# Graph kernel on one core: edge bookkeeping moved into the stage that makes the relation tables

## The edit

`setup`, `seg_weights`, `items` and `item_links` are no longer stages. The kernel begins with `last_edges`, which now also loads `x`, makes the identity matrix and packs the edges. All else of the four stages goes into `layer1_tables`: the edge counts, item lists and scans run on VectorE, the DMAs of it on GpSimd's queue, and the small matmuls and transposes on TensorE, each at a fixed step between two node tiles. ScalarE now copies both halves of each product (VectorE did one). The tables stage makes 49 tiles, no longer 50, and is unrolled. The relation weights are loaded at the end of `layer0`. The links are made there too. The new code is that of the old stages, moved, except for these parts:

```diff
-        setup(env)
-        seg_weights(env)
-        items(env)
...
-        item_links(env)
...
+                sp.wait_ge(fill, 3)
+                whole = FULLP * CH
+                for t, name in ((di, "dst"), (si, "src")):
+                    sp.dma_start(t[0:FULLP, :], A[name][0:whole].rearrange("(p f) -> p f", f=CH)).then_inc(el, 16)
+                    sp.dma_start(t[FULLP:FULLP + 1, 0:REST], A[name][whole:E].rearrange("(a f) -> a f", a=1))\
+                        .then_inc(el, 16)
+                for c in range(0, RT - 1, 12):
+                    sp.dma_start(X[:, c:c + 12, :], A["x"][c * P:(c + 12) * P, :].rearrange("(t p) d -> p t d", p=P))\
+                        .then_inc(xl, 16)
...
+                    .then_inc(kept, 16)
+                sp.wait_ge(packed, 1)
...
+                def pack():
+
+                    v.wait_ge(el, 64)
+                    chain(v.tensor_scalar(di, di, 13, None, ALU.logical_shift_left))
+                    v.tensor_tensor(di, di, si, ALU.bitwise_or).then_inc(packed, 1)
...
+                    if j == 6:
+                        pack()
...
+                sp.wait_ge(d.rows_ready, 2 * R)
+                for r in range(R):
+                    sp.dma_start(relation_weights(env)[:, :, r * D:(r + 1) * D],
+                                 A["L1_gnn_W_rel"][r, :, :].rearrange("(k p) o -> p k o", p=P)).then_inc(next_w, 16)
+                sp.wait_ge(next_w, 16 * R)
...
+STEP_COUNTS, STEP_RANKS, STEP_ITEMS = 10, 11, 13
+STEP_TOTALS, STEP_CARRIES = (18, 23, 29, 34), (19, 24, 30, 35)
+STEP_ROWS = 41
...
+                sp.wait_ge(padded, 3)
+                whole = FULLP * CH
+                for t, name in (("ends", "dst"), ("starts", "src"), ("kinds", "edge_type_8")):
+                    sp.dma_start(b[t][0:FULLP, :], A[name][0:whole].rearrange("(p f) -> p f", f=CH))\
+                        .then_inc(ends_in, 16)
+                    sp.dma_start(b[t][FULLP:FULLP + 1, 0:REST], A[name][whole:E].rearrange("(a f) -> a f", a=1))\
+                        .then_inc(ends_in, 16)
                 load_rows(sp, lb, [(bias[:, :], A["L1_gnn_bias"])])
...
+                for t in range(RT):
                     for s in range(2):
                         sp.wait_ge(out[s], t + 1)
-                        sp.dma_start(view[bass.ds(t * P, P), s * q * D:(s + 1) * q * D], o[:, s, :]).then_inc(st[s], 16)
+                        sp.dma_start(view[t * P:(t + 1) * P, s * q * D:(s + 1) * q * D], o[:, s, :]).then_inc(st[s], 16)
                 for s in range(2):
-                    sp.wait_ge(st[s], 16 * NT)
+                    sp.wait_ge(st[s], 16 * RT)
...
+                pool.wait_ge(fst, 1)
+                for t, name in (("dst", "dst_d"), ("src", "src_d"), ("rel", "rel_d")):
+                    pool.dma_start(scan_view(env[name]), b[t]).then_inc(put_e, 16)
+                pool.wait_ge(put_e, 48)
+                pool.wait_ge(cst, 5)
+                dst = env["dst_d"].rearrange("c e -> (c e)")
+                row = lambda a: a.rearrange("(a f) -> a f", a=1)
+                pool.dma_start(b["prv"][0:1, 1:CH], row(dst[0:CH - 1])).then_inc(near_in, 16)
+                pool.dma_start(b["prv"][1:P, :], dst[CH - 1:EP - 1].rearrange("(p f) -> p f", f=CH)).then_inc(near_in, 16)
+                pool.dma_start(b["nxt"][0:P - 1, :], dst[1:EP - CH + 1].rearrange("(p f) -> p f", f=CH))\
+                    .then_inc(near_in, 16)
+                pool.dma_start(b["nxt"][P - 1:P, 0:CH - 1], row(dst[EP - CH + 1:EP])).then_inc(near_in, 16)
+
...
+                pool.wait_ge(itc, 1)
+                for k in range(3):
+                    pool.dma_start(env["item_d"][k, :].rearrange("(g p) -> g p", p=P), itT[:, k, :]).then_inc(put_i, 16)
+                pool.wait_ge(put_i, 48)
+                with nc.allow_non_contiguous_dma("one value per item"):
+                    pool.dma_start(cf[:, :], env["item_d"][0, :].rearrange("(g p) -> p g", p=P)).then_inc(back, 16)
+                    pool.dma_start(tl[:, :], env["item_d"][1, :].rearrange("(g p) -> p g", p=P)).then_inc(back, 16)
+                for k in range(2):
+                    pool.dma_start(rrow[0:1, k, :], env["item_d"][k + 1:k + 2, :]).then_inc(back, 16)
+
+
+                pool.wait_ge(idx, 1)
+                for g in range(IG):
+                    for k, name in enumerate(("dst_d", "src_d", "rel_d")):
+                        pool.indirect_dma_start(out=erow[:, g, k, :], out_offset=None, in_=env[name][:, :],
+                                                in_offset=bass.IndirectOffsetOnAxis(ap=ci[:, g:g + 1], axis=0))\
...
+                pool.wait_ge(gat, 16 * 3 * IG)
...
+                pool.wait_ge(links, 2)
...
+                pool.wait_ge(fin, 1)
+                pool.dma_start(scan_view(env["wgt_d"]), b["eq"]).then_inc(put_w, 16)
+                pool.wait_ge(put_w, 16)
+                for g in range(IG):
+                    pool.indirect_dma_start(out=erow[:, g, 3, :], out_offset=None, in_=env["wgt_d"][:, :],
+                                            in_offset=bass.IndirectOffsetOnAxis(ap=ci[:, g:g + 1], axis=0))\
+                        .then_inc(gat_w, 16)
...
-                def body(t):
-                    v.wait_ge(mm[0], t + 1)
-                    wait(v, st[0], 16 * t)
-                    v.tensor_copy(o[:, 0, :], psO[0][:, :]).then_inc(out[0], 1)
...
+                v.wait_ge(ends_in, 96)
+                v.wait_ge(cst, 5)
+                df = b["dst"]
+                chain(v.tensor_copy(df, b["ends"]))
+                chain(v.tensor_copy(b["src"], b["starts"]))
+                chain(v.tensor_copy(b["kind"], b["kinds"]))
+                chain(v.scalar_tensor_tensor(out=b["rel"], in0=b["src"], scalar=float(R), in1=b["kind"],
+                                             op0=ALU.mult, op1=ALU.add))
+                v.sem_inc(fst, 1)
...
+                for t in range(1, NT):
+                    chain(v.tensor_scalar(b["hits"], df, float(min(t * P, N)), 0.0, ALU.is_lt, ALU.add,
+                                          accum_out=cnt[:, t:t + 1]))
+                v.sem_inc(cs, 1)
+                v.wait_ge(bs, 1)
...
+                v.wait_ge(itt, 1)
+                v.tensor_copy(itT[:, :, :], psi).then_inc(itc, 1)
+
+                v.wait_ge(near_in, 64)
+                chain(v.tensor_tensor(b["nst"], df, b["prv"], ALU.is_equal))
...
+                kinds(0)
+                tables()
+                seg_forward(v, chain, b, H)
+                seg_backward(v, chain, b, H)
+                take(0)
+                kinds(1)
+                seg_forward(v, chain, b, H)
+                item_links()
+                seg_backward(v, chain, b, H)
+                take(1)
+                chain(v.tensor_scalar(b["wsum"], b["wsum"], 1.0, None, ALU.max))
+                v.reciprocal(b["eq"], b["wsum"]).then_inc(fin, 1)
+                v.wait_ge(fin, 1)
+                for g in range(IG):
+                    v.wait_ge(tr, g + 1)
+                    s = slice(g * P, (g + 1) * P)
+                    ins = None
+                    for k, name in enumerate(("item_dst", "item_src", "item_rel", "item_wgt")):
+                        ins = v.tensor_copy(env[name][:, s], pt[g % 2][:, k, :])
+                    ins.then_inc(cp, 1)
+                v.wait_ge(cp, IG)
 
...
+                def aside(t):
+
+                    if t == STEP_COUNTS:
+                        pe.wait_ge(cst, 5)
+                        pe.wait_ge(cs, 1)
+                        pe.matmul(psb, ones[:, :], cnt[:, :], start=True, stop=True).then_inc(bs, 1)
+                    if t == STEP_RANKS:
...
+                    if t in STEP_TOTALS:
+                        pe.wait_ge(b["tot_ready"], STEP_TOTALS.index(t) + 1)
+                        for k in range(2):
+                            last = pe.transpose(b["psT"][:, k, :], b["tot"][:, k * H:(k + 1) * H], ident[:, :])
+                        last.then_inc(b["totT_ready"], 1)
+                    if t in STEP_CARRIES:
+                        n = STEP_CARRIES.index(t)
+                        pe.wait_ge(b["car_ready"], n + 1)
+                        pe.transpose(b["psC"], b["car"][:, n % 2:n % 2 + P], ident[0:H, 0:H]).then_inc(b["carT_ready"], 1)
+                    if STEP_ROWS <= t < STEP_ROWS + IG:
+                        g = t - STEP_ROWS
+                        if g == 0:
+                            pe.wait_ge(lows, 1)
+                            pe.wait_ge(gat_w, 16 * IG)
+                        wait(pe, cp, g - 1)
+                        for k in range(4):
+                            last = pe.transpose(pt[g % 2][:, k, :], erow[:, g, k, :], ident[:, :])
+                        last.then_inc(tr, 1)
+
+                transpose(0)
...
+                transpose(0)
+                for t in range(RT):
+                    if t + 1 < RT:
+                        transpose(t + 1)
+                    product(t, 0)
+                    product(t, 1)
```

(183 more changed lines are left out.)

591 lines of the change are left out of this document (115 added, 476 removed).

## The computation

```python
edge_index = jnp.stack([src, dst])
h = jnp.maximum(_layernorm(x), 0.0)
x = x + L0(h)      # agg[src] = h[dst], the last edge of a node wins; concat(h, agg) @ W.T + b
h = jnp.maximum(_layernorm(x), 0.0)
x = x + L1(h)      # seg = dst*8 + type: mean of h[src] per seg, @ W_rel[type], summed; root, gelu, norm
h = jnp.maximum(_layernorm(x), 0.0)
x = x + L2(h)      # attention over the edges, 4 heads: softmax by dst
h = jnp.maximum(_layernorm(x), 0.0)
x = x + L3(h)      # prelu(h @ W_pre), segment sum over the edges, W_post
```

## Where the time went without the edit

| | before |
|---|---|
| time, median of 3 runs | 4814.96 us (4812.89 to 4816.35) |
| the profiled execution, its time and its span | 4814.5 us, span 4812.7 us |
| mean granted TensorE clock | 0.794 of full speed |
| busy: TensorE, VectorE, ScalarE, GpSimd | 3296.0, 2986.6, 1190.9, 2757.9 us |
| bytes moved by DMA | 492.18 MB |

### Its profile

The page is one execution under the profiler, slowest core; times in us unless marked ns, Lnnn a source line. Parts: engine busy times, 40 slices in busy tenths (PEclk is TensorE's granted clock), DMA queues, the critical chain, the costliest instruction groups (busy, mean ns, idle before and its releaser), DMA issues. The chain is left out here.

```text
span 4812.7 us, 63885 instructions
## 1 busy us (share of the span) xinstructions
PE 3296.0 (68%) x10648; PEld 1875.3 (39%) x10649; DVE 2986.6 (62%) x7926; ACT 1190.9 (25%) x3593; POOL 2757.9 (57%) x2830
## 2 busy tenths in 40 slices
PE   0003189996777777773777777777648888888887
PEld 0002164443444434442444444444335444344433
DVE  5558661116666666664777777777784555555555
ACT  0000222222222222221555555555433000000000
POOL 0020430007777777774777777777403777777776
PEclk9999999997887887886666676666778776777777
DMA  2000323334333333333444444444202333333333
GB/s 79 18 23 6 99 60 140 148 149 114 112 110 110 112 111 111 112 111 95 125 125 125 124 121 125 125 125 125 71 4 92 110 112 110 111 111 110 111 110 99
DMA packets 209125, 492.18 MB, mean 102 GB/s; under 512 B 57542, under 2 KB 100364, under 8 KB 208990
## 3 DMA queue, kind: packets, MB, share of 16 engines
q0 software_dynamic: 131872, 362.21, 26.7%
q1 hardware_dynamic: 77118, 128.70, 7.6%
HBM read 408.72 MB, written 87.31 MB: 103 GB/s over the span
## 5 line engine op out<-in xcount | busy, mean ns | idle before, releaser
L1709 POOL DMA_INDIRECT Hh<-rel_t,a_r_idx x882 | 838.5, 951 | 627.0 <-ACT a_r_idx L1722 358.6
L1743 DVE TENSOR_TENSOR b_sums<-b_sums,a_ps 128x256 f32 x1764 | 742.0, 421 | 563.2 <-PE a_ps L1750 546.3
L1328 POOL DMA_INDIRECT Hh<-z_t,at_r_idx x882 | 935.9, 1061 | 270.2 <-issue 251.4
L1709 POOL DMA_INDIRECT a_G<-m_t,a_r_idx x882 | 835.5, 947 | 329.0 <-issue 244.9
L1750 PE MATMUL a_ps<-a_G,a_S 128*128 128x256 f32 x1764 | 808.6, 564 | 213.9 <-DVE a_S L1735 79.0
L1623 PE MATMUL at_ps<-at_gw,at_S 128*128 128x260 f32 x1764 | 828.7, 591 | 184.0 <-DVE b_sums L1458 133.7
L1750 PE MATMUL a_ps<-Hh,a_S 128*128 128x256 f32 x1764 | 706.9, 502 | 299.6 <-issue 119.0
L1750 PEld LDWEIGHTS a_ps<-a_G,a_S 128*128 128x128 f32 x1764 | 374.8, 258 | 617.7 <-DVE a_S L1735 294.8
L1750 PEld LDWEIGHTS a_ps<-Hh,a_S 128*128 128x128 f32 x1764 | 340.0, 231 | 614.8 <-issue 259.6
L1623 PEld LDWEIGHTS at_ps<-at_gw,at_S 128*128 128x128 f32 x1764 | 386.2, 271 | 370.9 <-issue 139.7
L1458 DVE TENSOR_TENSOR b_sums<-b_sums,at_ps 128x260 f32 x882 | 372.4, 422 | 103.8 <-DVE b_sums L1458 47.9
(11 more groups left out here) (353 smaller groups left out, 3564.1 us busy)
## 6 DMA issues: line engine op xcount, KB each, us to landing
rel_t<-t_o SPq DMA_DIRECT2D x100, 512.0 KB, 2.6
at_drow<-item_ldst_d SPq DMA_DIRECT2D x49, 576.0 KB
Hh<-rel_t,a_r_idx POOLq DMA_INDIRECT x882, 2.8
Hh<-z_t,at_r_idx POOLq DMA_INDIRECT x882
a_G<-m_t,a_r_idx POOLq DMA_INDIRECT x882, 2.8
z_t<-a_o SPq DMA_DIRECT2D x49, 132.0 KB, 2.0
h_d<-Hh SPq DMA_DIRECT2D x5, 1280.0 KB, 5.5
m_t<-m_o SPq DMA_DIRECT2D x50, 128.0 KB, 1.7
```

Source lines behind the costliest of these rows:

```text
L1328: pool.indirect_dma_start(out=G[:, b, k, :], out_offset=None, in_=env["z_t"][:, :], in_offset=bass.IndirectOffsetOnAxis(ap=r_idx[:, b, k:k ...
L1709: pool.indirect_dma_start(out=self.G[:, k, :], out_offset=None, in_=self.table[:, :], in_offset=bass.IndirectOffsetOnAxis(ap=self.r_idx[:, ...
L1743: v.tensor_tensor(to, to, self.ps[k % NS][:, :], ALU.add).then_inc(self.added, 1)
```

## Expected

Stages stood one behind the other, so the time before was the sum of TensorE's and VectorE's work and after could near their maximum. 4815 - 374 - 20 + 5 + 38 = 4464; predicted 4462 us, range 4425 to 4505.

## Measured

Run time went down by 7.5%.

The kernel after takes 4453.28 us (median of 4 runs, 4452.82 to 4453.83) against 4814.32 us before (median of 4): 361.04 us less, ratio 0.9249, 95% interval 0.9235 to 0.9263. The forecast was 4462 us.

The account below looks back on a forecast made before the run.

Parts of the forecast that it names:

- 374 us go at the front, and about 5 us are added to the search: First three stages, about 374 us, removed; edge and `x` loads and packing add about 5 us to the search.
- About 20 us of the links go: Links stage, a 24 us window: about 20 us of it removed.
- The tables stage takes about 400 us, 38 longer: Tables stage: step 10 at about 115 us, 38 tiles make 270, asides and waits some 15; TensorE stalls after two tiles.
- Single-row loads block SP's queue for 16 us each: Edge loads: single-row loads block SP's queue 16.03 us each, holding VectorE until 57.30 us and delaying the table stores.
- TensorE waits again at step 10 for the counts: Tables stage: TensorE stalls again at step 10 for counts needing 57 us more; step 10 at about 115 us.
- VectorE's 200 us fit, and the later steps have slack: Tables stage: VectorE's moved work, 200 us, fits beside TensorE's 349 us; steps after step 10 have slack.
- ScalarE doesn't bind: Tables stage: ScalarE needs about 3.5 us per tile against TensorE's 7.1, so it doesn't bind.
- the sum of 4464: Whole kernel: 4815 less 374 and 20, plus 5 and 38, gives 4464 us.
- The way to slower: Tables stage granted 1.2 GHz: products take 349 us more, about 4820 us; chance of slower by over 0.2% 0.02.

## Looking back

### Why the prediction was right

The main cause is overlap, with a share that can be named. Before, the edge counts, item lists, kind counts and item rows stood as stages of their own, 374 us in which TensorE was busy for 14 us; then the relation tables took 362 us in which VectorE was busy for 61 us. Now both run in one stage of 405 us. With the same kernel and the same work, but with TensorE's small steps put before its first tile so that nothing overlaps, the time was 4684.83 us: the overlap is worth 231.55 of the 361.04 us.

The other 130 us need no overlap. In that run without overlap the bookkeeping took 284 us where it had taken 374, nearly all of it because VectorE idled 88 and no longer 174 us: a wait of 36.9 us for the shifted edges and one of 40.0 us for the rows of the items are gone; GpSimd now fetches both, the first while VectorE counts the edges and the second beside the scans. The links' stage gave 21 us, the early weights 11, the products 8 (a fiftieth tile, worth 7, is no longer made) and the attention 4; the search took 7 us back, and some 2 us are not placed.

Part of what the overlap hides need not have been there. With its five 127-row loads split into 112 and 15 rows, and nothing else changed, the kernel before took 4737.24 us, 78.0 us less; the changed kernel still waits 55.6 us for such loads. What the overlap is worth once the loads are fast was not measured.

Point by point:

- **374 us go at the front, and about 5 us are added to the search.** Right: 369 us were to be gained, and layer 0 starts 367.3 us earlier.
- **About 20 us of the links go.** Right: 21.2 us.
- **The tables stage takes about 400 us, 38 longer.** The size was right: from the first product to layer 1's first gather it took 405.6 us, before 362.6, so 43 more. TensorE stalled after two tiles as forecast, for 38.4 us. With 7 us saved by the tile that is no longer made, some 12 us are left (an estimate, 43 + 7 - 38): the small steps, and slower products after the stall (9.25 us for the tile at 402 us, 7.03 for a later one; in the idle stretch from 385 to 400 us the granted clock was 0.50, the level of 1.2 GHz).
- **Single-row loads block SP's queue for 16 us each.** Wrong, although the size fitted. With the three single-row loads left out the queue was blocked just as long (16.26 and 16.59 us), and TensorE stalled for 38.45 us. The cause is the three loads of 127 rows: they run on one of the 16 DMA engines. While they do, the DMA share is 0.06, one row of 3324 bytes is under way at a time, and 412.3 KB at 26 GB/s take 16 us. Split into 112 and 15 rows on the same queue, they let the time fall to 4412.95 us, and the stall was gone. The trace before puts the long issue on the single-row line only because that instruction came next in the queue behind a slow load; its first single-row issue took just 0.49 us. The wrong cause did the sum no harm, for the change kept the same loads in the same queue, and the delay had been read from the trace.
- **TensorE waits again at step 10 for the counts.** It didn't. VectorE was the one that waited there, 13.7 us for TensorE. TensorE reached that step at 468 us, 123 us into the stage, and the counts were ready before. The forecast had 115 us for both and left no room for which comes last.
- **VectorE's 200 us fit, and the later steps have slack.** Right: 197.41 us. The whole of TensorE's waiting behind step 10 for VectorE was 1.2 us. With the stall gone (4412.95 us) VectorE still waited 17.5 us at step 10 for TensorE.
- **ScalarE doesn't bind.** Right: it was busy for 136.78 us of the 405, 2.8 us per tile where 3.5 were forecast.
- **Left out of the sum.** The relation weights: in the trace before, TensorE waited 15.6 us for them at the stage's start, and the change loads them during layer 0. From layer 0's start to the first product it took 10.6 us less. This and 5.2 us by which the attention became shorter, less the 5 us by which the tables stage grew more than forecast, are the 10 us by which 4453 lies under the sum of 4464. So the nearness of the number is partly luck: gains of 16 us were missed, and the stage's excess took 5 of them back. With the late load put back alone the time was 4458.69 us, 5.4 us more, for the stall hid the rest. Why the attention became shorter stays open; it took 1386 to 1390 us in all runs of the changed kernel and its variants, and 1391 to 1392 in the kernel before, with its loads split or not. Its code did not change, and the granted clock was 0.69 there against 0.68.
- **The way to slower** (the tables at 1.2 GHz because heavy work begins 370 us earlier) did not come: the granted clock was 0.94 in the stage, with the low part at its start and in the idle stretch, and 0.80 in the sums of layer 1 behind it, before and after.

### What to carry to other kernels

When one stage leaves TensorE idle and a later one leaves VectorE idle, weigh them by each engine's busy time and the waits that tie them; here 200 us of VectorE work fitted under 349 us of products with the small TensorE steps fixed between tiles. A small step that both engines must meet costs only the one that comes first. Before hiding a slow stage, ask why it is slow: splitting five loads of 127 rows into 112 and 15 took 78 us off the kernel before; splitting three took 40 off the one after, where they stood ahead of the table stores in one queue. The place counts as well: two such loads at the start of the changed kernel's search cost VectorE a wait of only 3.0 us, for it had other work meanwhile. A long DMA issue does not show that this DMA is the slow one: here a load of 2.8 KB took 16 us to issue. Look at the DMA share of the window (0.06 is one engine of 16) and at what was issued ahead of it.

### What was not expected of the hardware

- 127 rows from SP's queue ran at 26 GB/s, one packet of 3324 bytes at a time (DMA share 0.06, one engine of 16), and the issues behind them were held for 6.25, 15.47 and 16.48 us. From GpSimd's queue the same loads, or 112 + 15 rows from SP's, cost VectorE a wait of 11.6 or 10.8 us, where it had waited 55.6.
- GpSimd's issue of a gather took 0.94 us, but up to 1.62 us in the stretch in which VectorE ran its four scans of 128 x 831. In the timeline of the kernel after:

```profile
506.92 0.95 POOL L899 DMA_INDIRECT Hh<-rel_d,item_chunk  x1 [0.30 <-issue]
...
507.08 7.66 DVE L743 TENSOR_TENSOR_SCAN b_sums<-b_sums 128x831 f32<-128x831 f32 x4
...
508.17 1.56 POOL L899 DMA_INDIRECT Hh<-dst_d,item_chunk  x1 [0.30 <-issue]
510.03 1.61 POOL L899 DMA_INDIRECT Hh<-src_d,item_chunk  x1 [0.30 <-issue]
511.95 1.61 POOL L899 DMA_INDIRECT Hh<-rel_d,item_chunk  x1 [0.30 <-issue]
513.87 1.62 POOL L899 DMA_INDIRECT Hh<-dst_d,item_chunk  x1 [0.30 <-issue]
515.80 0.94 POOL L899 DMA_INDIRECT Hh<-src_d,item_chunk  x1 [0.30 <-issue]
```

The scans end at 514.74 us, and the gather issued at 515.80 takes 0.94 us again. In five other runs of the changed kernel and its variants the four gathers issued during these scans took 1.55 to 1.63 us as well. In the run without overlap, where VectorE's next work comes sooner, four gathers issued during the second group of scans took 1.68 to 2.17 us. One of 1.68 us was issued while VectorE multiplied tiles of 128 x 831, and one of 0.94 us as well. So the scans go with slow issues in every trace, and may not be the only work that does. It cost nothing here, for GpSimd had slack; the cause was not tested alone.
